# Attention on eight cores: banks for sums, queries and contexts rearranged, and part of the sums on two column groups of TensorE

## The diff under test

Before, half a bank pair each: contexts of three units (PC, PC, PX), and one bank (PQ, in PX) that queries and sums share. After: contexts of two units (PC, PC), sums in PL and queries in PQ (the halves of PX). ScalarE copies a finished context from PSUM to CE (the first half of TMP), and VectorE multiplies CE by the inverse sum. The steps summed by TensorE are 19, 22, 25 and 28 of a unit instead of 30 and 31 (in the last three units eight steps). They are summed with a matrix of 32 columns that hold 1/32, the two halves of a step into partitions 0 to 31 and 32 to 63 of PL; VectorE adds these 64x512 to ACC. Then ACC is folded and one f32 matmul sums it into PL. Query matmuls are spread over 30 of 32 steps. Outside attention, one matrix of constants (NROW) is dropped and its factor moved into an activation.

```diff
-NDVE = 30
+PE_SUMS = (19, 22, 25, 28)
 def on_pe(U, n):
-    return n >= NDVE or (U == NU - 1 and n > NST // 2 and n % 2 == 1)
+    return n in PE_SUMS or (U >= NU - 3 and n >= 20 and n % 2 == 0)
-Q0, Q1 = 4, 27
+Q0, Q1 = 2, 31
-        CB = (half(PC, 0), half(PC, 1), half(PX, 0))
+        CB = (half(PC, 0), half(PC, 1))
+        PL = half(PX, 0)
         PQ = half(PX, 1)
+        CE = TMP[:, 0:512]
...
         def pe_q(t, w, j0, j1):
                 if j == 0:
-                    if w >= 2:
-                        t.wait_ge(aLn, w - 1)
-                    elif w == 0:
+                    if w == 0:
                         t.wait_ge(aLv, 1)
+                    else:
+                        t.wait_ge(aQe, w + 2)
...
         def pe_ctx(t, s):
-                    t.wait_ge(vCtx, U - 2)
+                    t.wait_ge(aCE, U - 1)
...
-            if n == NST - 1:
-                t.wait_ge(vFold, U + 1)
-                t.matmul(PQ, ONESF[:, :], RL[:, :], start=False, stop=False)
             if on_pe(U, n):
                 for k in range(2):
-                    mm = t.matmul(PQ, ONES[:, :], half(pslot(s), k),
-                                  start=(n == FIRST_PE[U] and k == 0), stop=(n == NST - 1 and k == 1))
-                if n == NST - 1:
-                    mm.then_inc(tL, 1)
+                    mm = t.matmul(PL[32 * k:32 * k + 32, :], ONE32[:, :], half(pslot(s), k),
+                                  start=(n == FIRST_PE[U]), stop=(n == LAST_PE[U]))
+                if n == LAST_PE[U]:
+                    mm.then_inc(tP, 1)
+
+        def pe_sum(t, U):
+            t.wait_ge(vFold, U + 1)
+            t.matmul(PL, ONESF[:, :], RL[:, :], start=True, stop=True).then_inc(tL, 1)
...
                 pe_scores(t, s)
+                if unit_end(s - 4) is not None:
+                    pe_sum(t, unit_end(s - 4))
...
+        def ac_ctx_evict(sc, U):
+            sc.wait_ge(tC, IDX[U, NST - 1] + 1)
+            sc.wait_ge(vRope, min(U + 3, NU))
+            if U > 0:
+                sc.wait_ge(vCtx, U)
+            sc.activation(CE, CB[U % 2], AF.Copy).then_inc(aCE, 1)
...
                 if unit_end(s - 3) is not None:
-                    ac_ln_sum(sc, unit_end(s - 3))
-                if unit_end(s - 4) is not None:
-                    ac_inv_sum(sc, unit_end(s - 4))
+                    ac_ctx_evict(sc, unit_end(s - 3))
+                if unit_end(s - 5) is not None:
+                    ac_ln_sum(sc, unit_end(s - 5))
+                if unit_end(s - 6) is not None:
+                    ac_inv_sum(sc, unit_end(s - 6))
...
         def dv_ctx(v, U):
-            v.wait_ge(tC, IDX[U, NST - 1] + 1)
+            v.wait_ge(aCE, U + 1)
             v.wait_ge(aRL, U + 1)
-            v.tensor_tensor(qc(U // 2, U % 2), CB[U % 3], RL[:, :], ALU.mult).then_inc(vCtx, 1)
+            v.tensor_tensor(qc(U // 2, U % 2), CE, RL[:, :], ALU.mult).then_inc(vCtx, 1)
...
-                if n == LAST_DVE[U]:
+                if n == LAST_PE[U] + 1:
+
                     v.wait_ge(vAcc, ADDS[s])
+                    v.wait_ge(tP, U + 1)
+                    v.tensor_tensor(acc(tt)[0:64, 0:CH], acc(tt)[0:64, 0:CH], PL[0:64, :],
+                                    ALU.add).then_inc(vPS, 1)
+                if n == NST - 1:
+                    v.wait_ge(vAcc, ADDS[s])
+                    v.wait_ge(vPS, U + 1)
                     v.tensor_tensor(RL[:, :], half(acc(tt), 0), half(acc(tt), 1),
                                     ALU.add).then_inc(vFold, 1)
+                if unit_end(s - 7) is not None:
+                    dv_ctx(v, unit_end(s - 7))
                 if s - 8 in QEND:
                     dv_rope(v, QEND[s - 8])
-                if unit_end(s - 5) is not None:
-                    dv_ctx(v, unit_end(s - 5))
```

More of the change, by code:

```diff
@@ L45, in on_pe @@
 def on_pe(U, n):
-    return n >= NDVE or (U == NU - 1 and n > NST // 2 and n % 2 == 1)
+    return n in PE_SUMS or (U >= NU - 3 and n >= 20 and n % 2 == 0)
 FIRST_PE = [min(n for n in range(NST) if on_pe(U, n)) for U in range(NU)]
-LAST_DVE = [max(n for n in range(NST) if not on_pe(U, n)) for U in range(NU)]
+LAST_PE = [max(n for n in range(NST) if on_pe(U, n)) for U in range(NU)]
 ADDS = []
@@ L112, in build_program @@
         ONES = sb("ONES", [128, 128], BF16)
+        ONE32 = sb("ONE32", [128, 32], BF16)
         ONESF = sb("ONESF", [128, 128], F32)
@@ L122, in build_program @@
         BSN = sb("BSN", [128, 128], BF16)
-        NROW = sb("NROW", [1, 128], F32)
         CST = sb("CST", [128, 2], F32)
@@ L144, in build_program @@
             "vConst", "vCast", "vWS", "vLG", "vCh", "vGX", "vLP", "vXB", "vRCS"))
-        vAcc, vFold, vCtx, vT, vRope, vX2, vY = (sem(n) for n in (
-            "vAcc", "vFold", "vCtx", "vT", "vRope", "vX2", "vY"))
+        vAcc, vPS, vFold, vCtx, vT, vRope, vX2, vY = (sem(n) for n in (
+            "vAcc", "vPS", "vFold", "vCtx", "vT", "vRope", "vX2", "vY"))
         aSq, aXC, aLG, aR, aE, aG, aNM, aSq2, aLv, aRst = (sem(n) for n in (
             "aSq", "aXC", "aLG", "aR", "aE", "aG", "aNM", "aSq2", "aLv", "aRst"))
-        aP, aLn, aRL, aQe = sem("aP"), sem("aLn"), sem("aRL"), sem("aQe")
+        aP, aLn, aRL, aQe, aCE = (sem(n) for n in ("aP", "aLn", "aRL", "aQe", "aCE"))
         tSq, tWS, tTS, tLow, tG, tM2, tO, tVar = (sem(n) for n in (
             "tSq", "tWS", "tTS", "tLow", "tG", "tM2", "tO", "tVar"))
-        tS, tC, tL, tQ, tW = (sem(n) for n in ("tS", "tC", "tL", "tQ", "tW"))
+        tS, tC, tP, tL, tQ, tW = (sem(n) for n in ("tS", "tC", "tP", "tL", "tQ", "tW"))
         block = ctx.enter_context(nc.Block())
@@ L339, in pe_second_pass @@
                 t.matmul(half(PA, k), BSN[:, :], half(LP, k), start=True, stop=False)
-                mm = t.matmul(half(PA, k), NROW[:, :], LGS[0:1, k * CH:(k + 1) * CH],
+                mm = t.matmul(half(PA, k), ONESF[0:1, :], LGS[0:1, k * CH:(k + 1) * CH],
                               start=False, stop=True)
@@ L408, in pe_ctx @@
                     t.wait_ge(aQe, U + 1)
-                elif U == 2:
-                    t.wait_ge(aLv, 1)
                 else:
-                    t.wait_ge(vCtx, U - 2)
+                    t.wait_ge(aCE, U - 1)
             for k in range(2):
-                mm = t.matmul(CB[U % 3], vtile(2 * n + k), half(pslot(s), k),
+                mm = t.matmul(CB[U % 2], vtile(2 * n + k), half(pslot(s), k),
                               start=(n == 0 and k == 0), stop=(n == NST - 1 and k == 1))
@@ L417, in pe_ctx @@
             if n == FIRST_PE[U]:
-                t.wait_ge(aQe, min(U + 4, NU))
-                if U > 0:
+                if U == 0:
+                    t.wait_ge(aLv, 1)
+                else:
                     t.wait_ge(aLn, U)
-            if n == NST - 1:
-                t.wait_ge(vFold, U + 1)
-                t.matmul(PQ, ONESF[:, :], RL[:, :], start=False, stop=False)
             if on_pe(U, n):
                 for k in range(2):
-                    mm = t.matmul(PQ, ONES[:, :], half(pslot(s), k),
-                                  start=(n == FIRST_PE[U] and k == 0), stop=(n == NST - 1 and k == 1))
-                if n == NST - 1:
-                    mm.then_inc(tL, 1)
+                    mm = t.matmul(PL[32 * k:32 * k + 32, :], ONE32[:, :], half(pslot(s), k),
[5 more added lines that the diff above has]
+            t.matmul(PL, ONESF[:, :], RL[:, :], start=True, stop=True).then_inc(tL, 1)
         def pe_attention(t):
@@ L440, in pe_attention @@
                 pe_ctx(t, s)
+            pe_sum(t, NU - 1)
         def pe_out(t):
@@ L523, in ac_second_pass @@
             sc.wait_ge(tM2, 1)
-            sc.activation(NM, PA[:, :], AF.Copy).then_inc(aNM, 1)
+            sc.activation(NM, PA[:, :], AF.Copy, scale=-1.0 / (128 * D)).then_inc(aNM, 1)
             for i in range(DT):
@@ L537, in ac_ln_sum @@
             sc.wait_ge(tL, U + 1)
-            sc.activation(RL[:, :], PQ, AF.Ln).then_inc(aLn, 1)
+            sc.activation(RL[:, :], PL, AF.Ln).then_inc(aLn, 1)
+        def ac_ctx_evict(sc, U):
[4 more added lines that the diff above has]
+            sc.activation(CE, CB[U % 2], AF.Copy).then_inc(aCE, 1)
         def ac_inv_sum(sc, U):
@@ L568, in ac_attention @@
                 if unit_end(s - 3) is not None:
-                    ac_ln_sum(sc, unit_end(s - 3))
-                if unit_end(s - 4) is not None:
-                    ac_inv_sum(sc, unit_end(s - 4))
+                    ac_ctx_evict(sc, unit_end(s - 3))
[3 more added lines that the diff above has]
+                    ac_inv_sum(sc, unit_end(s - 6))
+            ac_ctx_evict(sc, NU - 1)
             ac_ln_sum(sc, NU - 1)
@@ L609, in dv_bsum @@
             v.wait_ge(vWS, 2)
-            v.tensor_scalar(BSN[:, :], BSUM[:, :].broadcast_to([128, 128]), -1.0 / (128 * D), None,
-                            ALU.mult).then_inc(vWS, 1)
+            v.tensor_copy(BSN[:, :], BSUM[:, :].broadcast_to([128, 128])).then_inc(vWS, 1)
         def dv_route(v, F):
```

(23 more changed lines are left out.)

## The program it belongs to

```python
x = x + 0.5 * ffn(layernorm(x))
x = x + attn(layernorm(x))
x = x + 0.5 * ffn(layernorm(x))      # x: 2 x 4096 x 4096

# attn: 32 heads of 128, 8 kv heads, keys and values from a paged cache (512 blocks of 16 = 8192 keys)
q = rope(h @ Wq)
scores = einsum('bhsd,bhtd->bhst', q, K) / sqrt(128)
ctx = einsum('bhst,bhtd->bhsd', softmax(scores), V)
return ctx @ Wo

# ffn: router of 8 experts, rank 16 each
scores = 8 * softmax(x @ Wr.T + br)
out = 2 * einsum('bshr,hor,bsh->bso', einsum('bsd,hrd->bshr', x, A), B, scores)
```

## The kernel as it stood

| what | value |
|---|---|
| time, median of 3 runs | 3153.86 us |
| the profiled execution | 3154.31 us; span of its slowest core 3152.7 us |
| mean granted clock of TensorE, that core | 0.991 |
| TensorE busy (matmul) | 3030.3 us, 96% |
| VectorE busy | 2481.6 us, 79% |
| ScalarE busy | 2284.1 us, 72% |
| chain that ended last | PE 89%, ACT 4%, issue 3%, DVE 2%, DMA 1% |
| exponential of a step, 128x1024 (ScalarE) | 1028 ns |
| logarithm / eviction of a query, 128x512 (ScalarE) | 593 / 606 ns |

### Its profile

The page is one execution under the profiler, slowest core; times in us unless marked ns, Lnnn a source line. Parts: engine busy times, 40 slices in busy tenths (PEclk is TensorE's granted clock), DMA queues, the critical chain, the costliest instruction groups (busy, mean ns, idle before and its releaser), DMA issues.

```text
span 3152.7 us, 44301 instructions; the slowest of 8 cores (3144.6 to 3152.7 us)
## 1 busy us (share of the span) xinstructions
PE 3030.3 (96%) x13516; PEld 1292.4 (41%) x13516; DVE 2481.6 (79%) x2280; ACT 2284.1 (72%) x2382; POOL 121.9 (4%) x234
## 2 busy tenths in 40 slices
PE   7899999999999999999999999999999999999995
PEld 2334444444444444444444444444444334444441
DVE  3589999999999999999999999999999960000005
ACT  4578888888888888888888888888888861111110
POOL 0100000001000100000000000000100000000000
PEclk9899999999999999999999999999999999999998
DMA  8610032004100411140123003200310356533327
GB/s 242 112 33 18 18 55 34 17 18 66 24 18 18 71 18 19 31 62 18 20 41 53 17 18 50 38 17 17 58 31 11 73 153 142 121 67 68 67 46 273
DMA packets 61177, 179.15 MB, mean 57 GB/s; under 512 B 7956, under 2 KB 16276, under 8 KB 56340
## 3 DMA queue, kind: packets, MB, share of 16 engines
q0 software_dynamic: 33120, 104.99, 20.9%
q1 hardware_dynamic: 27828, 71.32, 6.9%
HBM read 251.11 MB, written 21.76 MB: 87 GB/s over the span
## 4 chain that ended last, share of the span: by engine, by line
PE 89%; ACT 4%; issue 3%; DVE 2%; DMA 1%; DVEq 0%; ACTq 0%; POOL 0%; SPq 0%; POOLq 0%
PE PC L414 17%; PE PB L397 15%; PE PA L397 13%; PE PX L384 13%; PE PX L414 8%; PE PB L453 7%; PE PA L453 7%; PE PX L426 2%; PE PX L423 2%; ACT PT L564 2%; PE PX L286 1%; PE PC L284 1%; PE PX L292 1%; DVE ACC L699 1%; ACT QC L564 1%
## 5 line engine op out<-in xcount | busy, mean ns | idle before, releaser
L699 DVE TENSOR_TENSOR ACC<-ACC,PT 128x1024 f32<-128x1024 f32 x1242 | 1451.5, 1218 | 45.6 <-ACT PT L564 34.9
L564 ACT ACTIVATE PT<-PA 128x1024 bf16<-128x1024 f32 x714 | 734.0, 1028 | 98.6 <-PE PA L397 57.8
L564 ACT ACTIVATE PT<-PB 128x1024 bf16<-128x1024 f32 x714 | 733.5, 1027 | 91.3 <-PE PB L397 59.5
L384 PE MATMUL PX<-XB,WQ 128*128 128x512 bf16 x1984 | 669.2, 379 | 15.5 <-ACT RL L538 15.5
L699 DVE TENSOR_TENSOR ACC<-ACC,QC 128x1024 f32<-128x1024 f32 x543 | 643.9, 1217 | 17.7 <-ACT QC L564 13.3
L397 PE MATMUL PB<-QC,KT 128*128 128x512 bf16 x2048 | 608.7, 379 | 24.9 <-ACT PT L564 13.3
L397 PE MATMUL PA<-QC,KT 128*128 128x512 bf16 x2048 | 608.7, 379 | 11.7 <-ACT PT L564 7.5
L414 PE MATMUL PC<-PT,VT 128*128 128x512 bf16 x1892 | 562.6, 379 | 0.0
L564 ACT ACTIVATE QC<-PA 128x1024 bf16<-128x1024 f32 x310 | 318.8, 1028 | 42.7 <-PE PA L397 29.9
L564 ACT ACTIVATE QC<-PB 128x1024 bf16<-128x1024 f32 x310 | 318.5, 1028 | 41.4 <-PE PB L397 29.6
L397 PEld LDWEIGHTS PB<-QC,KT 128*128 128x128 bf16 x2048 | 185.2, 97 | 315.3 <-issue 128.2
(11 more groups left out here) (190 smaller groups left out, 1594.5 us busy)
## 6 DMA issues: line engine op xcount, KB each, us to landing
WQ<-wq POOLq DMA_DIRECT2D x64, 512.0 KB, 5.4
XB<-wo POOLq DMA_DIRECT2D x32, 1024.0 KB, 8.5
KT<-kt POOLq DMA_DIRECT2D x64, 256.0 KB, 4.2
VT<-vt POOLq DMA_DIRECT2D x64, 256.0 KB, 4.3
QC<-x SPq DMA_DIRECT2D x20, 512.0 KB, 18.8
XB<-x SPq DMA_DIRECT2D x19, 512.0 KB, 7.8
QQ<-QQ SPq DMA_DIRECT2D x128, 64.0 KB, 2.1
y<-XB SPq DMA_DIRECT2D x10, 512.0 KB, 9.9
```

The lines of the kernel that those rows point to most:

```text
L384: mm = t.matmul(PQ, wq(h, j), half(xb(j), tt), start=(j == 0), stop=(j == DT - 1))
L564: sc.activation(pslot(s), SC[s % 2][:, :], AF.Exp, bias=-SHIFT, scale=ISQ).then_inc(aP, 1)
L699: v.tensor_tensor(acc(tt), acc(tt), pslot(s), ALU.add).then_inc(vAcc, 1)
```

## On the chip

New time over old: 1.0118, so slower.

The kernel after the change takes 3191.32 us, the median of 3 runs, against 3153.86 us before, 1.0118 times as long (95% interval 1.0095 to 1.0141).

A forecast was written before the change was run, and what follows sets the result against it. In attention TensorE and VectorE bound the kernel together, TensorE's own work deciding. A unit floor of 37.2 us plus 0.5 us of waits made 37.7 us, +0.7 x 62 = +43 us, less about 8: 3188 us, range 3138 to 3230.

The forecast's parts named there:

- that price, 0.10 us each way: TensorE in attention: changing between 128 columns and a narrow group costs 0.10 us twice, four times a unit: 0.8 us.
- the two groups run together: TensorE's sums in attention: both groups of a pair run together, so four pairs take 1.7 us per unit.
- VectorE's relief: VectorE in attention: 1.7 us less work per unit, which alone gives back at most TensorE's 0.65 us of idle time.
- The period of before: Attention before the change: 27 fold pairs in 1000 us, so a unit takes about 37.0 us.
- the 0.65 us: TensorE in attention before the change: idle 0.65 us of each unit of about 37.0 us.
- TensorE's work only 0.2 us above a period: Attention after the change: TensorE's floor is 37.2 us per unit, above the period of before, about 37.0 us.
- 0.5 us of waits: TensorE in attention: waits on ScalarE's copy, evictions and the query bank, estimated at 0.5 us per unit, making 37.7 us.
- The 8 us: End of attention and overlap: about 8 us off, for last units where more adds leave VectorE and for partly overlapped waits.
- 164 slots: TensorE's unit in attention: 128 for scores and contexts, 32 for queries, four for the fold, at 0.216 us: 35.5 us.
- pairs run one after the other: Case for TensorE's sums in attention: the narrow matmuls of a pair do not overlap, time near 3235 us.
- The way to the other side: Attention: changeovers hide behind the pairs' own loads and waits, a unit takes 36.5 us, total 3125 us; faster overall given 0.20.

## Afterwards

### Why the prediction was right, and where its terms were off

The main cause of the 37 us is what TensorE pays to change from 128-column matmuls to a group of 32 columns and back, in a stage that TensorE bounds. The prediction took that price, 0.10 us each way, from the 10-column matmuls of the output projection in the kernel before, and it held in attention: the narrow pair starts 0.10 us late and the matmul after it 0.11. A pair costs 0.42 us and a unit has four of them, so the sums went from 0.86 to 1.68 us per unit, 0.82 us more. Shown by what removes it: with 128-column matmuls of only half the sums, the same four slots but no changeover, the kernel took 0.9951 times the time of the kernel before, where the change has 1.0118. That is 52.7 us less than the change (3136.5 us on a chip on which the kernel before takes 3151.5), and the waits on ScalarE were still there.

- That the two groups run together was an assumption of the prediction; no row of before showed it. It is now measured: with one group instead of two the kernel took as long as with both (1.0118 times the kernel before in either case, 38.31 and 38.32 us per unit), and with every pair issued twice 56.8 us more, one slot of 0.216 us per added pair. The Trainium skill, "TensorEngine Tiling (Array Packing)", section "Key Properties", says that different tiles work in parallel and that a change of tiling mode drains TensorE. The traces are in line with both: two narrow matmuls in one slot, and 0.20 us for in and out. Whether the 0.20 us is a drain or a weight load that could not run ahead, these runs don't tell apart.
- VectorE's relief was forecast at 1.7 us per unit and to be worth little. In 400 us of attention it went from 387 to 367 busy us. The relief showed where VectorE had been the fullest engine, after the last query: there a stretch between two folds fell from 39.19 to 36.37 us. In the body TensorE's waits fell by 0.15 us per unit. The waits of the scores for exponentials halved (10.0 to 5.0 us in 1000 us); with the queries spread over 28 steps instead of 30 they came back to 10.1 us, which speaks for the spread of the queries (24 of 32 steps before, 30 after) and not VectorE's relief as their cause; no run changed VectorE's load alone, so it stays open.
- The period of before was mis-sized, and with it the margin. The prediction counted 27 folds in 1000 us and took 37.0 us per unit, and took TensorE's losses as the 0.65 us that the view of busy time leaves. Measured over 56 units it is 37.65 us, of which 1.37 us is lost. A count of 27 is only good to one in 27, and idle time misses every gap shorter than the 0.16 us by which the drawn bar of a matmul covers the next start. So the kernel before lost twice as much in waits as assumed.
- The waits were forecast to add 0.5 us per unit. This step failed as a term of the sum. The wait for the query bank is there, 0.44 us per unit, but TensorE's waits in all went down, from 1.37 to 1.22 us: it took the place of older ones. With the queries started two steps later this wait was gone and nothing was gained (1.0137 times the kernel before), because the scores then waited for exponentials instead.
- That the total fits so closely is luck in this part: two errors cancel. The prediction had TensorE's work only 0.2 us above a period that was 0.65 us too short, and added 0.5 us of waits to it, +0.7; measured are 0.82 us more work less 0.15 us of waits, +0.67. The total, 3188 us against 3191.3, was close, but its parts were not: the changeover is all of the loss and the waits are none of it.
- The 8 us that the prediction took off for the last units and for overlap were about 4: of the 41.5 us that 62 units make, 37.3 were left. Two of its sums are a little off: 164 slots of 0.216 us are 35.4 us, not 35.5, and pairs run one after the other would have given 3188 + 54 = 3242 us, not 3235. Neither decides anything.
- The way to the other side that the prediction named, a changeover hidden behind the pairs' own loads, did not happen. Had it, the time would have been near 0.9951 times that of before, 3138 us, as in the run without changeovers, and not 3125: that figure leaves out the same waits.

### What to carry to other kernels

When TensorE bounds a stage, weigh small column-group matmuls by the starts around them, not by the array they leave free: here a visit cost 0.20 us, nearly one 128x512 slot, so two groups used once per visit gained nothing (1.0118 times the kernel before with them, 1.0124 times with plain 128-column matmuls, each with an interval of about 0.002 to either side; 38.32 and 38.33 us per unit). With each pair issued twice in one visit the added pair cost one slot and no second changeover, so more pairs in one visit would share that cost. Read a period from two marks many units apart, and TensorE's losses as period less slots, not as the idle time of the profile. And before crediting a change with a removed wait, ask what else would hold the engine at that place: one step without queries had 0.86 us of TensorE's work against 1.03 us of exponential, and the wait only moved.

### What the runs showed of the hardware

- Two narrow matmuls with different column groups and different data started in one slot, with a bar only 0.01 us longer than a full matmul's (0.39 against 0.38 us), and took no more time than one: 38.31 us per unit with one group, 38.32 with two.
- The price of going to narrow matmuls and back was the same for 10 columns in the output projection of the kernel before (starts 0.53 us apart where two matmuls take 0.43) and for the groups of 32 in attention, about 0.10 us each way.
- In the kernel after, the weight load of a 128-column matmul is usually drawn about 0.21 us ahead of its matmul. The load of a narrow group (92 ns) never was, and neither was that of the 128-column matmul that follows one. The loads (start us, length us) at the sum whose matmuls start at 1205.71, 1206.24 and 1206.57:

```profile
1205.50 0.31 PEld L414 LDWEIGHTS PC<-PT,VT 128*128 128x128 bf16 x2
1206.24 0.10 PEld L425 LDWEIGHTS PX<-PT,ONE 128*32 128x32 bf16 x2 [0.42 <-issue]
1206.56 0.10 PEld L386 LDWEIGHTS PX<-XB,WQ 128*128 128x128 bf16 x1 [0.23 <-issue]
```

- The Trainium skill, "TensorEngine Tiling (Array Packing)", section "Restrictions", says that column tiling turns the fast weight load off, which may be part of the 0.10 us; no run here separates it.
- VectorE's add of 512 columns with an operand in PSUM took 679 ns on 64 partitions and 675 ns on 32: half the partitions saved it next to nothing. The fold, as many columns on 128 partitions and from SBUF alone, took 693 ns.
